# One chunk sum fewer on GpSimd, and both tiles of the last pair but one finished by GpSimd

### What is the reference?

```python
dg = conditions @ down_gamma; db = conditions @ down_beta
ug = conditions @ up_gamma;   ub = conditions @ up_beta
w_down = down_project[None] * dg[:, None, :] + db[:, None, :]
act = relu(einsum('bsd,bdh->bsh', x, w_down))
w_up = up_project[None] * ug[:, None, :] + ub[:, None, :]
x = x + (einsum('bsh,bhd->bsd', act, w_up) + x)
```

### What does the change do?

Group 5 (pairs 6 and 7) no longer has a chunk sum: GpSimd skips add_chunks(5), and TensorE forms its row sums in two passes over the transposed data. For pair 14, VectorE no longer adds the ub part of the second tile, ScalarE makes the ub part of both tiles, GpSimd adds them one tile at a time after pair 13, and the store waits for both. On VectorE, add_x(13) stands before multiply_ug(14).

```diff
-SUMMED = (0, 1, 2, 3, 4, 5)
+SUMMED = (0, 1, 2, 3, 4)
...
-            sp.wait_ge(resid_ready, LATE + 1)
-            sp.wait_ge(late_tile_added, 1)
+            sp.wait_ge(late_tile_added, 2)
             sp.dma_start(out_rows[:, tiles_of(LATE, 1), :], out_sb[:, tiles_of(LATE, 1), :]).then_inc(out_done, 16)
...
-            def add_ub_to_tile(n):
+            def add_ub_to_tile(n, j):
                 pool.wait_ge(resid_ready, n + 1)
-                pool.wait_ge(ub_part_ready, 2 * BY_POOL.index(n) + 1)
-                tile = slice(2 * n, 2 * n + 1)
+                pool.wait_ge(ub_part_ready, 2 * BY_POOL.index(n) + j + 1)
+                tile = slice(2 * n + j, 2 * n + j + 1)
                 nc.gpsimd.tensor_tensor(out_sb[:, tile, :], out_sb[:, tile, :],
-                                        ub_part[:, BY_POOL.index(n) % UB_SLOTS, 0:1, :],
+                                        ub_part[:, BY_POOL.index(n) % UB_SLOTS, j:j + 1, :],
                                         ALU.add).then_inc(late_tile_added, 1)
...
             add_chunks(4)
             add_down(3)
-            add_chunks(5)
             add_down(4)
...
             add_ub(13)
-            add_ub_to_tile(LATE)
+            add_ub_to_tile(LATE, 0)
+            add_ub_to_tile(LATE, 1)
...
-                for j in range(1 if n == LATE else 2):
+                for j in range(2):
                     nc.scalar.activation(ub_part[:, i % UB_SLOTS, j, :], ub[:, :], ACT.Copy,
                                          scale=act_sum[:, n, j:j + 1]).then_inc(ub_part_ready, 1)
...
             def add_x(n):
                 dve.wait_ge(act_sum_ready, n + 1)
-                if n == LATE:
-                    dve.wait_ge(ub_added, 1)
...
             add_x(12)
+            add_x(13)
             multiply_ug(14)
-            add_x(13)
-            add_ub_to_tile(LATE)
             add_x(14)
             multiply_ug(15)
             add_rest(15)
```

More of the change, by code:

```diff
@@ L113, in adapter_kernel @@
         ug_part_ready = sem("ug_part_ready")
-        ub_added = sem("ub_added")
         resid_ready = sem("resid_ready")
@@ L385, in add_x @@
                                                op0=ALU.mult, op1=ALU.add).then_inc(resid_ready, 1)
[L387 to L392, removed]
             def add_rest(n):
```

### What did one profiled run look like?

The page is one execution under the profiler, slowest core; times in us unless marked ns, Lnnn a source line. Parts: engine busy times, 40 slices in busy tenths (PEclk is TensorE's granted clock), DMA queues, the critical chain, the costliest instruction groups (busy, mean ns, idle before and its releaser), DMA issues. The chain is left out here.

```text
span 41.5 us, 1112 instructions
## 1 busy us (share of the span) xinstructions
PE 35.1 (85%) x377; PEld 24.4 (59%) x377; DVE 28.1 (68%) x51; ACT 27.7 (67%) x72; POOL 30.3 (73%) x38
## 2 busy tenths in 40 slices
PE   0999968999999999999999999999999955993000
PEld 0997646675777665748755865566698421680000
DVE  2000330654691969988889997799999899999300
ACT  0195414137889969997997599798699779970000
POOL 3200060748299999999999999898999999999000
PEclk9999999999999999999999999999999999999999
DMA  0196999999999998100660700920840570396891
GB/s 0 43 278 148 280 312 328 333 391 339 403 399 395 410 399 304 63 24 18 235 253 14 255 0 8 410 95 0 332 182 0 237 284 0 150 377 239 306 391 61
DMA packets 4406, 9.02 MB, mean 217 GB/s; under 512 B 1008, under 2 KB 1456, under 8 KB 4400
## 3 DMA queue, kind: packets, MB, share of 16 engines
q1 hardware_dynamic: 3872, 8.49, 54.9%
q10 hardware_dynamic: 528, 0.46, 3.6%
HBM read 4.75 MB, written 4.19 MB: 215 GB/s over the span
## 5 line engine op out<-in xcount | busy, mean ns | idle before, releaser
L171 POOL TENSOR_TENSOR out_sb<-out_sb,ub_part 128x512 f32<-128x512 f32 x14 | 17.7, 1280 | 0.3
L263 ACT ACTIVATE ub_part<-ub,act_sum 128x256 f32<-128x256 f32 x29 | 13.1, 497 | 0.1
L373 DVE TENSOR_TENSOR up_ps<-up_ps,ug 128x512 f32<-128x512 f32 x14 | 9.5, 697 | 2.3 <-ACT act_sum L253 2.1
L237 ACT ACTIVATE xT<-xT_ps 128x512 f32<-128x512 f32 (+1 forms) x11 | 8.6, 784 | 3.0 <-PE xT_ps L487 2.8
L187 POOL TENSOR_TENSOR chunk_sum<-xT 128x256 f32<-128x256 f32 (+1 forms) x6 | 5.5, 914 | 6.2 <-ACT xT L237 6.1
L504 PE MATMUL down_ps<-xT,dp_sb 128*64 128x128 f32 (+1 forms) x88 | 9.3, 331 | 0.5 <-DMA dp_sb<-in_L_cond_down_project 0.5
L383 DVE SCALAR_TENSOR_TENSOR out_sb<-x_sb,up_ps 128x512 f32<-128x512 f32 x14 | 9.4, 681 | 0.3
L541 PE MATMUL up_ps<-up_sb,act 64*128 64x257 f32 x56 | 8.9, 414 | 0.0
L164 POOL TENSOR_TENSOR down_sum<-scaled 128x128 f32<-128x128 f32 (+1 forms) x11 | 6.4, 584 | 0.8 <-DVE scaled L352 0.6
L487 PEld LDWEIGHTS xT_ps<-ident,x_sb 64*128 64x128 f32 x128 | 5.6, 143 | 1.8 <-issue 1.1
L504 PEld LDWEIGHTS down_ps<-xT,dp_sb 128*64 128x64 f32 x88 | 5.0, 136 | 2.6 <-DVE scaled L352 0.7
(11 more groups left out here) (41 smaller groups left out, 18.7 us busy)
## 6 DMA issues: line engine op xcount, KB each, us to landing
x_sb<-in_x SPq DMA_DIRECT2D x5, 512.0 KB, 7.3
out<-out_sb SPq DMA_DIRECT2D x4, 512.0 KB, 2.8
out<-out_sb SPq DMA_DIRECT2D x7, 256.0 KB, 2.0
x_sb<-in_x SPq DMA_DIRECT2D x6, 256.0 KB, 4.5
out<-out_sb ACTq DMA_DIRECT2D x1, 256.0 KB, 2.3
up_sb<-in_L_cond_up_project ACTq DMA_DIRECT2D x2, 64.0 KB, 3.7
up_cond<-in_L_cond_up_gamma SPq DMA_DIRECT2D x1, 128.0 KB, 4.2
up_cond<-in_L_cond_up_beta SPq DMA_DIRECT2D x1, 128.0 KB, 4.0
```

What stands on the lines that cost most here:

```text
L171: nc.gpsimd.tensor_tensor(out_sb[:, tiles, :], out_sb[:, tiles, :], ub_part[:, BY_POOL.index(n) % UB_SLOTS], ALU.add).then_inc(out_ready, 1)
L237: nc.scalar.activation(xT[:, g % 2, 0:2 * cols].rearrange("d (m r p) -> d r m p", r=2, p=HALF), xT_ps[:, :, 0:cols].rearrange("d r (m p) - ...
L263: nc.scalar.activation(ub_part[:, i % UB_SLOTS, j, :], ub[:, :], ACT.Copy, scale=act_sum[:, n, j:j + 1]).then_inc(ub_part_ready, 1)
L373: nc.vector.tensor_tensor(scaled_to, block_ps, ug[:, :].unsqueeze(1).to_broadcast([P, 2, D]), ALU.mult).then_inc(ug_part_ready, 1)
```

### How long did it take before?

| what | before |
|---|---|
| time, median of 3 (lowest to highest) | 45.06 us (43.3 to 45.14) |
| the profiled execution: time, span | 43.39 us, 41.5 us |
| busy: TensorE (PE), VectorE (DVE) | 35.1 us (85%), 28.1 us (68%) |
| busy: ScalarE (ACT), GpSimd (POOL) | 27.7 us (67%), 30.3 us (73%) |
| granted TensorE clock | full speed in every slice |
| DMA, mean | 217 GB/s |

### What did the forecast say?

It took no single engine to set the pace at group 5, and GpSimd's pair 14 store to go last, 0.3 to 0.6 us after the last store before; the sum was +0.5 us, 45.5 us against 45.06, range 43.8 to 46.0.

### Faster or slower?

The kernel now needs 2.0% more time.

The change made the kernel slower. Comparable runs gave a ratio of 1.0202 to the kernel before (95% interval 1.0148 to 1.0257). A second timing of the same two kernels gave 1.0142 (1.0091 to 1.0194). At some 43.4 us that is 0.6 to 0.9 us.

What follows compares the result with a forecast made beforehand.

Steps and rivals of the forecast that it cites:

- The second pass delays everything behind it by 0.43 us: Group 5 row sums, eight matmuls instead of four: TensorE reaches pair 4's up product, and VectorE's scaling starts, about 0.43 us later.
- 0.2 to 0.4 us of it reach the end: After group 5: VectorE has few gaps, so 0.2 to 0.4 us of TensorE's delay was expected at the kernel's end.
- GpSimd's gain of 1.29 us ends at the next sum of halves that waits for the late scaling: GpSimd after the removed chunk sum: the 1.29 us freed is lost waiting for group 5's late scaling; each later sum waits too.
- VectorE's list is 0.3 to 0.5 us shorter, which cancels the delay there: Kernel end: without its 0.48 us tile operation, VectorE's last operation and store come 0.3 to 0.5 us sooner, cancelling the delay.
- GpSimd ends last: Kernel end: two tile adds of 0.72 us make pair 14's store last, at about 39.1 to 39.4.
- The strongest way to the other side: GpSimd's adds of pairs 11 to 13 start and end over 1 us earlier; VectorE's list sets the end, for 44.6 us.
- The level: Whole kernel: 45.5 us against the median of 45.06, or 43.9 for the profiled execution's 43.39.

### Why was the prediction right, and where its steps were off?

The prediction said: slower by about 0.5 us, from two places. The main cause of the slowdown is TensorE's second pass over group 5. It took 1.03 us instead of 0.60, and the delay stayed to the end: with the second pass alone, GpSimd still making the chunk sum, the kernel took 1.0107 times as long (1.0067 to 1.0148), and its last store came 0.41 us later after a common point in the trace. TensorE had no slack to take it up: none of its matmul rows between 14.4 and 33.4 us shows idle time ahead, before or after. The second cause is the end, where GpSimd has two tile adds of pair 14 instead of one: with the end changed alone, the last store left 0.24 and 0.28 us later in two traces, and the span ended 0.1 to 0.2 us later; its two ratios, 1.0006 and 1.0116, don't settle it. With the whole change the last store left 0.68 us later.

- "The second pass delays everything behind it by 0.43 us": right. From the start of group 4's row sums, GpSimd reached pairs 11 to 13 after 18.88 us instead of 18.45, and after 18.45 again where TensorE kept one pass.
- "0.2 to 0.4 us of it reach the end": too little. 0.42 us reached it with the second pass and no chunk sum as the only change. The prediction held that no single engine set the pace at group 5; TensorE did, as its rows without idle time show. And it counted the small idle times of VectorE as slack that soaks up delay. They are not: at 25.69 in the trace of before VectorE idled 0.22 us, and at 26.21 in the trace of after it idled 0.22 us as well, with the same releaser, TensorE. Idle time that ends on a wait for the delayed engine moves along with the delay.
- "GpSimd's gain of 1.29 us ends at the next sum of halves that waits for the late scaling": the conclusion was right, the place was one step too late. The gain was already gone at group 4's sum of halves, whose scaling had never been late: GpSimd idled 1.32 us there. Nor did each later sum wait: group 5's began 4.57 us after the row sums of group 4 in both traces, as GpSimd was busy with adds until then, and the first held up was group 6's, by 0.35 us. With GpSimd relieved and TensorE left with one pass (row sums of group 5 over the first chunk only), the last store came after 23.38 us instead of 23.39.
- "VectorE's list is 0.3 to 0.5 us shorter, which cancels the delay there": mis-sized. With the end changed alone, pair 15's store came 0.23 us sooner. The operation taken out was 0.48 us, but only 0.38 us of it was left at VectorE's last but one operation, and the last one then waited 0.19 us for TensorE's sum of 2x and the ub part. So in the changed kernel pair 15's store was not back where it was but 0.20 us later (0.43 less 0.23).
- "GpSimd ends last": right. The adds of pairs 11 to 13 took 3.79 us (3.80 before), the tile adds 1.42 us (1.44 forecast), and pair 14's store went last, at 39.56. By the forecast it was 39.1 to 39.4, with at most 0.3 us of delay in it; 0.42 us of delay arrived, and that execution was 0.09 us late from its start on (39.1 + 0.42 + 0.09 = 39.6).
- The strongest way to the other side, that relief would let GpSimd's last adds start over 1 us earlier, did not happen: their start moved by 0.43 us later.
- The level: the prediction worked from a median of 45.06 us over three runs, which was 44.14 over six, so its 45.5 us (45.06 + 0.5 would be 45.6) lies above the 44.48 measured, though the difference forecast (+0.5 us) was smaller than the one found. The offset of the level and that of the difference went opposite ways. That 44.48 lies inside the range of 43.8 to 46.0 us owes as much to the width of the range as to the mechanism.

Why do the costs add? Each engine runs its list in order, and the end is the later of two lists. Before, VectorE's store went 0.37 us after GpSimd's (38.79 and 38.42). With the end changed alone, the second tile add put GpSimd's store 0.61 us later (23.63 us after the row sums of group 4, against 38.42 - 15.40 = 23.02). The move of work from VectorE to GpSimd first used up the 0.37 us, and the other 0.24 us put off the last store. The second pass pushed both stores by the same 0.42 us. The Trainium skill, page "Perfetto Trace Analysis", section on the tensor engine's instruction, says that ScalarE, VectorE and GpSimd are strict FIFO; the trace agrees: GpSimd sat idle for 1.32 us ahead of group 4's sum, and the add of pair 1, next on its list, was not drawn forward although VectorE had finished its input by 15.1 us, 1.8 us before that sum.

### What carries over to other kernels?

Before taking work off an engine, look at what that engine does next: if it is a wait whose releaser isn't that work, the gain becomes idle time on the spot. Here 1.29 us taken from GpSimd bought nothing, and the 0.43 us put on TensorE, whose matmul rows show no idle time from 14.4 to 33.4 us, was paid in full. At the end of a kernel, compare when each engine's last store leaves: once the work moved takes longer than the gap between them, the other engine sets the end. Here the gap was 0.37 us and the store moved by 0.61. And when times of one kernel differ by more than the effect, measure in each trace from the last point that the change doesn't touch.

### What was unexpected on the hardware?

- The traces repeat far better than the times. The transposes of group 1 began between 6.20 and 7.01 us, by when x had arrived, and from there to the row sums of group 4 it was 9.07 to 9.09 us in all eight profiled executions.
- For one and the same kernel two timings gave ratios of 1.0006 (0.9953 to 1.0059) and 1.0116 (1.0049 to 1.0183). The two profiled executions, 43.34 and 44.23 us, differ by 0.89 us, and 0.81 us of that was there before anything that the change touches.
- A GpSimd add of 128x256 f32 shows as 0.72 to 0.74 us, two of them in a row as 1.42 from 38.11 (1.40 to 1.42 in the four traces that have them), and one of 128x512 as 1.28. So two adds of 128x256 took GpSimd 0.14 us longer than one of 128x512, on the path that set the end; a kernel with one add of 128x512 for pair 14 was not run. The Trainium skill, page "Perfetto Trace Analysis", section on the GPSIMD instruction, calls the reported span of one such instruction unreliable and advises the spacing of starts. With the end changed alone, the second tile add started 0.68 us after the first (38.15 and 37.47), near its reported 0.72.
